# Second recurrence: the second expert layer three steps behind, first in a tile's first step, and the tile's input added over four steps

**Profiler page.** The page is one execution under the profiler, slowest core; times in us unless marked ns, Lnnn a source line. Parts: engine busy times, 40 slices in busy tenths (PEclk is TensorE's granted clock), DMA queues, the critical chain, the costliest instruction groups (busy, mean ns, idle before and its releaser), DMA issues.

```text
span 1227.9 us, 59075 instructions
## 1 busy us (share of the span) xinstructions
PE 1103.5 (90%) x24226; PEld 996.7 (81%) x24226; DVE 983.9 (80%) x5029; ACT 627.2 (51%) x3088; POOL 0.2 (0%) x4
## 2 busy tenths in 40 slices
PE   5889888988898889887469999999999999999996
PEld 5778777877787777776358998899899899999986
DVE  4688888888888888888878878877887877777779
ACT  2444444444444444443346666666666666666674
POOL 0000000000000000000000000000000000000000
PEclk9999999999999999999999999999999999999999
DMA  5100000000000000000000000000000000000002
GB/s 190 29 15 26 26 26 13 26 26 26 13 26 26 26 13 26 26 22 5 20 3 3 3 3 3 3 3 3 4 3 3 3 3 3 3 3 3 3 3 70
DMA packets 10081, 22.48 MB, mean 18 GB/s; under 512 B 1976, under 2 KB 4160, under 8 KB 9920
## 3 DMA queue, kind: packets, MB, share of 16 engines
q1 hardware_dynamic: 9920, 20.22, 5.6%
HBM read 18.12 MB, written 2.10 MB: 16 GB/s over the span
## 4 chain that ended last, share of the span: by engine, by line
PE 76%; DVE 14%; ACT 5%; issue 3%; DMA 1%; SPq 0%; DVEq 0%; ACTq 0%
PE bank L314 25%; PE bank L473 15%; PE bank L482 14%; PE bank L292 9%; PE bank L443 6%; PE bank L437 6%; DVE hs L762 4%; ACT pre L609 4%; DVE pre L773 1%; DVE rh_hi L879 1%; DVE X L1187 1%; DVE X L957 1%; PE bank L359 1%; DVE X L895 1%; DMA pre<-in_ident 1%
## 5 line engine op out<-in xcount | busy, mean ns | idle before, releaser
L473 PE MATMUL bank<-early,Sh 128*128 128x128 f16 x2272 | 234.0, 220 | 4.6 <-DVE early L987 4.6
L482 PE MATMUL bank<-Sh,early 128*128 128x256 f16 x1136 | 231.1, 273 | 5.0 <-DVE early L1044 4.9
L314 PE MATMUL bank<-hs,early 128*128 128x8 f16 x4096 | 186.9, 169 | 53.6 <-DVE hs L762 50.9
L314 PEld LDWEIGHTS bank<-hs,early 128*128 128x128 f16 x4096 | 149.0, 105 | 93.9 <-DVE hs L762 89.7
L473 PE MATMUL bank<-early,Sl 128*128 128x128 f16 x1136 | 204.9, 220 | 0.0
L473 PEld LDWEIGHTS bank<-early,Sh 128*128 128x128 f16 x2272 | 182.8, 98 | 6.7 <-DVE early L987 6.4
L678 ACT ACTIVATE early<-bank,eb1s 128x128 f32<-128x128 f32 x568 | 170.6, 356 | 10.6 <-PE bank L473 5.7
L437 PE MATMUL bank<-h_parts,Sl 128*128 128x8 f16 x3072 | 151.9, 167 | 19.8 <-DVE h_parts L1023 19.4
L437 PEld LDWEIGHTS bank<-h_parts,Sl 128*128 128x128 f16 x3072 | 119.1, 97 | 51.1 <-DVE h_parts L1023 38.2
L482 PE MATMUL bank<-Sl,early 128*128 128x256 f16 x568 | 155.1, 273 | 0.0
L650 ACT ACTIVATE stage<-fg_sum 128x32 f32<-128x32 f32 x256 | 59.3, 232 | 165.6 <-DVE fg_sum L1007 165.5
(11 more groups left out here) (149 smaller groups left out, 2320.0 us busy)
## 6 DMA issues: line engine op xcount, KB each, us to landing
stage<-in_split SPq DMA_DIRECT2D x32, 384.0 KB, 3.2
X<-in_xT SPq DMA_DIRECT2D x4, 512.0 KB, 8.8
out<-rows_last SPq DMA_DIRECT2D x16, 128.0 KB, 2.4
pre<-in_w SPq DMA_DIRECT2D x1, 768.0 KB, 4.3
pre<-in_c SPq DMA_DIRECT2D x1, 768.0 KB, 6.7
pre<-in_u SPq DMA_DIRECT2D x1, 768.0 KB, 7.5
early<-in_eb SPq DMA_DIRECT2D x1, 640.0 KB, 3.8
stage<-in_split SPq DMA_DIRECT2D x1, 256.0 KB, 3.5
```

The lines of the kernel that those rows point to most:

```text
L314: last = nc.tensor.matmul(psum[:, m, :], w[:, gate, k, m * P:(m + 1) * P], a[:, k * B:(k + 1) * B], start=False, stop=False, skip_group_ch ...
L473: last = nc.tensor.matmul(out_, w[:, m, cols], x[:, h, k, :], start=k == 0 and n == 0, stop=k == K - 1 and n == 2)
L482: last = nc.tensor.matmul(acc, part[:, t % 2, j, :], w[:, m, f * D:(f + 1) * D], start=f == 0 and n == 0, stop=False, skip_group_check=True)
```

**Timings so far.**

| what | value |
|---|---|
| time, median of 3 runs | 1228.86 us (1227.91 to 1230.06) |
| the profiled execution: its time, its span | 1229.94 us, 1227.9 us |
| TensorE busy | 1103.5 us (90%) |
| VectorE busy | 983.9 us (80%) |
| ScalarE busy | 627.2 us (51%) |
| matmuls of the first expert layer (L473), 128x128, on the chain that ended last | 15% |
| matmuls of the second expert layer (L482), 128x256, on the chain that ended last | 14% |
| granted TensorE clock over the span | 0.998 |
| distance between starts of consecutive matmuls in the second recurrence: projection, up, down | 0.03, 0.055, 0.11 us |

**Computes.**

```python
def step(carry, xp_t):                      # third layer, x = x + hs
    c, h = carry
    gates = xp_t + h @ Wr
    f, o, g = jnp.split(gates, 3, axis=-1)
    sf = jax.nn.sigmoid(f)
    c_new = c * sf + (1.0 - sf) * jnp.tanh(g)
    h_new = jax.nn.sigmoid(o) * jnp.tanh(c_new)
    return ((c_new, h_new), h_new)
...
for e in range(E):                          # fourth layer, E = 4, x = x + this
    h = jax.nn.gelu(context_c @ ew1[e] + eb1[e], approximate=True)
    y = h @ ew2[e] + eb2[e]
    out = out + w_be[:, e][:, None, None] * mask[e][None, :, None] * y
shared = jax.nn.gelu(context_c @ sw1 + sb1, approximate=True) @ sw2 + sb2
return out + shared
```

**Change tried.** The second layer of a step's blocks is computed three steps later instead of two, with three slots instead of two for the hidden parts `Gh` and `Gl`; the step t=T does two steps' blocks, after which the distance is two again. In a tile's first step `down` stands before `up`. The four matmuls that add the tile's input are done one each in the blocks f=0, 2, 4 and 6 of the shared network. The eviction of a finished network (`finished_rows`) comes one step later.

```diff
--- before.py
+++ after.py
@@ -121,10 +121,10 @@
         late = early[:, :, :].rearrange("p i n -> p (i n)").bitcast(F32)
 
         G = late[:, 0:2 * MAX_BLOCKS * TC].rearrange("p (c j n) -> p c j n", c=2, n=TC)
-        Gh, Gl = (late[:, a * MAX_BLOCKS * TC:(a + 1) * MAX_BLOCKS * TC].bitcast(F16)
-                  .rearrange("p (c j n) -> p c j n", c=2, n=TC) for a in (2, 3))
-
-        x3_parts = late[:, 4 * MAX_BLOCKS * TC:4 * MAX_BLOCKS * TC + 2 * K * TC].bitcast(F16)\
+        Gh, Gl = (late[:, a * MAX_BLOCKS * TC // 2:(a + 3) * MAX_BLOCKS * TC // 2].bitcast(F16)
+                  .rearrange("p (c j n) -> p c j n", c=3, n=TC) for a in (4, 7))
+
+        x3_parts = late[:, 5 * MAX_BLOCKS * TC:5 * MAX_BLOCKS * TC + 2 * K * TC].bitcast(F16)\
             .rearrange("p (i h k n) -> p i h k n", i=2, h=2, k=K)
 
         Sh, Sl = sb("Sh", [P, SPLIT], F16), sb("Sl", [P, SPLIT], F16)
@@ -326,9 +326,16 @@
 
         ups = lambda t: max(0, min(t, LAST_UP) - FIRST_UP + 1)
 
+        def downs_at(t):
+
+            behind = [t - 3] if t < T else [T - 3, T - 2] if t == T else [t - 2]
+            return [s for s in behind if s >= FIRST_UP]
+
         def finished_at(t):
 
-            return [(q, m) for q, m, f in blocks_at(t - 3) if f == FC - 1]
+            return [(q, m) for s in downs_at(t - 1) for q, m, f in blocks_at(s) if f == FC - 1]
+
+        last_down = lambda t: ups(max(downs_at(t), default=0))
 
         def after(engine, signal, count):
 
@@ -479,14 +486,13 @@
 
                 acc = bank[5 + q % 2][:, 0:D]
                 for n, (part, w) in enumerate(((Gh, E2h), (Gh, E2l), (Gl, E2h))):
-                    last = nc.tensor.matmul(acc, part[:, t % 2, j, :], w[:, m, f * D:(f + 1) * D],
+                    last = nc.tensor.matmul(acc, part[:, t % 3, j, :], w[:, m, f * D:(f + 1) * D],
                                             start=f == 0 and n == 0, stop=False, skip_group_check=True)
-                if m == 0 and f == 0:
-
-                    for k in range(K):
-                        for h in range(2):
-                            last = nc.tensor.matmul(acc[:, k * P:(k + 1) * P], x[:, h, k, :], I64[:, :],
-                                                    start=False, stop=False, skip_group_check=True)
+                if m == 0 and f % 2 == 0:
+
+                    k, h = divmod(f // 2, 2)
+                    last = nc.tensor.matmul(acc[:, k * P:(k + 1) * P], x[:, h, k, :], I64[:, :],
+                                            start=False, stop=False, skip_group_check=True)
                 return last
 
             def step3_up(t):
@@ -502,12 +508,12 @@
 
             def step3_down(t):
 
-                if t > FIRST_UP + 1:
-                    pe.wait_ge(gl_ready, ups(t - 2))
-                    for j, (q, m, f) in enumerate(blocks_at(t - 2)):
+                for s in downs_at(t):
+                    pe.wait_ge(gl_ready, ups(s))
+                    for j, (q, m, f) in enumerate(blocks_at(s)):
                         if f == 0:
                             after(pe, y_ready, q - 1)
-                        last = down(t - 2, j, q, m, f, x3_of(t - 2))
+                        last = down(s, j, q, m, f, x3_of(s))
                     last.then_inc(down_done, 1)
 
             def time_products():
@@ -537,8 +543,12 @@
                 if t == TS:
                     time_products()
                 if t >= FIRST_UP:
+                    first = (t - FIRST_UP) % TS == 0
+                    if first:
+                        step3_down(t)
                     step3_up(t)
-                    step3_down(t)
+                    if not first:
+                        step3_down(t)
             for t in range(T, LAST_UP + 3):
                 if t == T + ROUTED:
                     token_weights()
@@ -687,8 +697,8 @@
             def hidden_high(t):
                 n = len(blocks_at(t))
                 act.wait_ge(gelu_ready, ups(t))
-                act.wait_ge(down_done, ups(t) - 2)
-                nc.scalar.activation(Gh[:, t % 2, 0:n, :], G[:, t % 2, 0:n, :], ACT.Identity).then_inc(gh_ready, 1)
+                act.wait_ge(down_done, ups(t) - 3)
+                nc.scalar.activation(Gh[:, t % 3, 0:n, :], G[:, t % 2, 0:n, :], ACT.Identity).then_inc(gh_ready, 1)
 
             act.wait_ge(x3_added, T)
             x3_high(T - CH)
@@ -1034,21 +1044,21 @@
 
                 n = len(blocks_at(t))
                 dve.wait_ge(gelu_ready, ups(t))
-                after(dve, down_done, ups(t) - 2)
-                nc.vector.tensor_copy(Gh[:, t % 2, 0:n, :], G[:, t % 2, 0:n, :]).then_inc(gh_ready, 1)
+                after(dve, down_done, ups(t) - 3)
+                nc.vector.tensor_copy(Gh[:, t % 3, 0:n, :], G[:, t % 2, 0:n, :]).then_inc(gh_ready, 1)
 
             def hidden_low(t):
 
                 n = len(blocks_at(t))
                 dve.wait_ge(gh_ready, ups(t))
-                nc.vector.tensor_tensor(Gl[:, t % 2, 0:n, :], G[:, t % 2, 0:n, :], Gh[:, t % 2, 0:n, :], ALU.subtract)\
+                nc.vector.tensor_tensor(Gl[:, t % 3, 0:n, :], G[:, t % 2, 0:n, :], Gh[:, t % 3, 0:n, :], ALU.subtract)\
                     .then_inc(gl_ready, 1)
 
             def finished_rows(t):
 
                 for q, m in finished_at(t):
                     i = NETS[q][0]
-                    dve.wait_ge(down_done, ups(t - 3))
+                    dve.wait_ge(down_done, last_down(t - 1))
                     src, bias = bank[5 + q % 2][:, 0:D], eb2b[:, m, :]
                     if m == 0:
                         dst, src, bias = X[:, :, i * TC:(i + 1) * TC], halves(src), halves(bias)
```

**Forecast.** TensorE was taken as the bound almost everywhere in the second recurrence, so only idle time could be won. Terms -6.3, -2.2, -0.4, +1.6 and +0.6 sum to -6.7 us: 1222.0 us, range 1218.5 to 1225.5.

**Outcome.** The kernel now needs 0.78% less time.

The changed kernel takes 1219.32 us (median of 4 runs, 1218.91 to 1219.74), the kernel before 1228.87 us (4 runs). The ratio is 0.9922 with a 95% interval of 0.9905 to 0.9939, so 9.6 us (7.5 to 11.7) faster.

The account below looks back on a forecast made before the run.

Parts of the forecast that it names:

- The spread additions: Second recurrence: spreading the input's four matmuls fills some slack, -0.4 us.
- The wait: Tile's first step, TensorE: 0.45 us lost before the first up matmul vanish; fourteen tiles gain, -6.3 us.
- The forecast's rival: First steps: later gelu and shifted evictions hold ScalarE's gate tanh 0.05 us every step, 12 us, about 1234 us; slower 0.03.
- Evening the load: Five-network tiles: about 13 steps without projections and with 2+2 blocks, each losing 0.17 us to the recurrence, vanish: -2.2 us.
- TensorE as the bound almost everywhere: Second recurrence: matmuls of consecutive steps follow without idle time, a two-block step with projections taking about 2.15 us.
- The evictions one step later: Finished rows partly move from u=7 to u=0: scan 0.15 us later, 18 times, less 0.06 won at u=7: +1.6 us.
- The tail: End of the kernel: one two-block second layer moves there from the latency-bound start, +0.6 us.
- the start: Start of the expert layers: taken as latency-bound, so no win counted for the two-block second layer that leaves it.

**Why the prediction was right.**

**The outcome and its main cause.** The forecast was 1222.0 us (1218.5 to 1225.5) for a kernel that took 1228.87; it took 1219.32. The main cause is the order of a tile's first step: TensorE stood idle 0.45 us there, until VectorE had made the low half of the tile's input, and now does the second layer in that time. With this one edit alone the kernel wins 6.1 us, and the first step of all 14 later tiles falls by 0.46 to 0.47 us; with everything but this edit it wins 3.1 us. The spread additions alone win 1.9 us and the third step of distance alone 1.5 us; the three add up to 9.5 us against 9.6 measured, closer than their intervals of 1 to 2 us would promise.

**The wait (forecast 6.3 us).** Right in mechanism and size: 14 times 0.47, less 0.05 in the step behind each, is 5.9 us by the steps' times. The reason why it wasn't given back was read off the rows of before: the recurrence of that step was done almost exactly when TensorE would arrive without the wait. Some 0.03 of the 0.05 us that the next step gives back can be seen: with the order alone changed it begins at the recurrence's pace, and the high weights' matmuls, which need the state's low half, start 0.29 us after the low weights' (809.92 to 810.21), in the kernel before 0.26 (813.88 to 814.14). The forecast's rival, that a later gelu holds ScalarE's gate tanh by 0.05 us in every step, did not happen: in every step from 33 to 254 that tanh starts 0.25 to 0.27 us after VectorE's sum of the gates, in the kernel before and in the changed one.

**Evening the load (forecast 2.2 us).** Right in direction, mis-sized. By the steps' times it is about 4 us: with the distance alone the six tiles of five networks win 4.7 us, of which some 0.6 are a second-layer block put off in two of them and paid for later. The forecast counted 13 steps with 2+2 blocks (two of the first layer, two of the second) and without projections, at 0.17 us; each such step gives 0.21 to 0.23 together with the 3+3 step behind it. Left out was that the high weights of that next step wait once more, for the state's low half, and that about half of the pairs with projections win 0.05 us too. The rows of the kernel before show such a pair, a step that begins without a wait (1085.40) and one that begins at the recurrence's pace (1087.50):

```profile
1085.30 0.27 PE L482 MATMUL bank<-Sh,early 128*128 128x256 f16 x1
...
1085.40 0.39 PE L437 MATMUL bank<-h_parts,Sl 128*128 128x8 f16 x10
...
1085.66 0.34 PE L443 MATMUL bank<-h_parts,Sh 128*128 128x16 f16 x8
...
1087.22 0.27 PE L482 MATMUL bank<-Sh,early 128*128 128x256 f16 x1
...
1087.27 0.18 DVE L1023 SCALAR_TENSOR_TENSOR h_parts<-gz,tcell 128x16 f16<-128x16 f32 x1
...
1087.50 0.41 PE L437 MATMUL bank<-h_parts,Sl 128*128 128x8 f16 x10
1087.57 0.17 DVE L1029 TENSOR_TENSOR h_parts<-stage,h_parts 128x16 f16<-128x16 f32 x1
...
1087.80 0.36 PE L443 MATMUL bank<-h_parts,Sh 128*128 128x16 f16 x8
```

The reader is to see two idle times: 0.28 us between 1087.22 and 1087.50 where 0.11 would do, and then 0.30 us from the low weights' matmuls to the high ones, which need the state's low half (L1029), where it is 0.26 in the other step. With five blocks in every step TensorE arrives later than the recurrence, and both vanish: two steps of 2.10 and 2.65 us become 2.25 and 2.26 (without projections), two of 2.10 and 2.82 become 2.43 and 2.44 (with them).

**The spread additions (forecast 0.4 us).** Too small: 1.2 us by the steps' times, 1.9 us (0.6 to 3.0) by the runs. In a tile of four networks the recurrence's 2.15 us hides most of the additions when each step has one, but not four at once: spread alone, the steps of 2.38 and 2.10 us become 2.21 and 2.16. The forecast started from TensorE as the bound almost everywhere, and so saw little slack for them. For tiles of four networks that start is wrong: their steps with and without projections take the same 2.14 to 2.15 us, though the former hold six more matmuls of 0.03 us: with them TensorE and the recurrence are about level, without them the recurrence sets the pace.

**The evictions one step later (forecast a loss of 1.6 us).** The loss was 2.6 us: 0.14 us in each of two steps of nine tiles. The 0.15 us for the state addition and the eviction in one step were right, the win of 0.06 us in the steps that they left (u=7) wasn't there: with the distance alone those steps keep their 2.15 us within 0.01. VectorE's rows of a step with u=0 in a tile of four networks, first the kernel before, then the changed one:

```profile
722.38 0.22 DVE L1007 TENSOR_REDUCE fg_sum<-bank 128x32 f32<-128x64 f32 x1
...
722.63 0.28 DVE L999 SCALAR_TENSOR_TENSOR X<-stage,X 128x128 f32<-128x128 f32 x1
...
723.02 0.29 DVE L1017 TENSOR_TENSOR_SCAN stage<-stage 128x64 f32<-128x64 f32 x1
```

```profile
719.07 0.23 DVE L1017 TENSOR_REDUCE fg_sum<-bank 128x32 f32<-128x64 f32 x1
...
719.33 0.28 DVE L1009 SCALAR_TENSOR_TENSOR X<-stage,X 128x128 f32<-128x128 f32 x1
...
719.52 0.41 DVE L1067 SCALAR_TENSOR_TENSOR X<-bank,early 128x256 f32<-128x256 f32 x1
...
719.86 0.28 DVE L1027 TENSOR_TENSOR_SCAN stage<-stage 128x64 f32<-128x64 f32 x1
```

From the gates' sum to the scan it is 0.64 us with one spare operation and 0.79 with both. The scan waits for ScalarE's two tanh's of the gates in any case. In a step with u=7 it starts 0.64 us after the sum with the 0.42 us eviction in between and, once that has moved away, 0.64 us after it too: one operation of up to 0.42 us there costs nothing, and taking it away gives nothing.

**The tail (forecast 0.6 us more).** Right: 0.64 us with the distance alone. One step's second layer is now done behind the last step of the recurrence. The 0.91 us of the changed kernel's profiled execution hold something else: its last nine matmuls ran at half rate, 0.19 to 0.21 us apart, where with the distance alone they ran 0.11 us apart; in both TensorE had waited 3.0 us before them. This differs between executions: with the order alone changed, where these instructions are those of before, most of the nine ran 0.21 us apart too, and the tail took 0.24 us more than in the kernel before. Two of these matmuls in the changed kernel, and two with the distance alone:

```profile
1212.86 0.42 PE L489 MATMUL bank<-Sl,early 128*128 128x256 f16 x1
1213.07 0.42 PE L489 MATMUL bank<-Sh,early 128*128 128x256 f16 x1
```

```profile
1220.48 0.27 PE L489 MATMUL bank<-Sl,early 128*128 128x256 f16 x1
1220.59 0.27 PE L489 MATMUL bank<-Sh,early 128*128 128x256 f16 x1
```

**The margin that stays.** The forecast's terms add up to 6.7 us won. Measured one by one by the steps' times they are 5.9 for the wait, 4.0 for the evened load, 1.2 for the additions, less 2.6 for the evictions and 0.6 for the tail: 7.9 us. Two wins were larger than forecast, one was smaller and the loss was larger; that these cancel in part, so that the total is nearer than its terms, is luck. The spans of the two profiled executions differ by 10.7 us: 1.1 in the first half, which the change doesn't touch, 1.65 in steps 19 and 20, the third and fourth with expert layers, and 8.0 in the rest; the runs differ by 9.6 (7.5 to 11.7).

The forecast put nothing for steps 19 and 20: it called the start, from which a second layer moves away, bound by a latency. In five of the seven traces TensorE still runs at half rate when step 19 begins, so that its wide matmuls take twice their time. The moment at which it comes back varies from execution to execution. In the kernel before it came back only after that step's second layer, and the step took 3.94 us; with the order alone changed, the same matmuls in the same step ran at full rate, and it took 2.38. So a part of the 1.65 us is the profiled execution's luck. Another part is the change's: with the third step of distance, step 19 has no second layer, and in the three kernels with it the step took 2.15 to 2.24 us, however late the rate came back, against 2.38 to 3.94 in the four without. Step 20, which keeps a second layer, took up to 2.85. How much of the 9.6 us this makes on the average is open.

**What to carry to other kernels.**

Where an engine works through its instructions in order and a periodic wait stands ahead of work that is ready, put the ready work first, and check with the trace that the recurrence behind it is no later than the engine would be: this one edit of order gave two thirds of the win, without a third slot. Evening the load wins where light steps are bound by a latency and heavy ones by the engine; look at it step by step, since a mean over steps shows neither. Shifting work by a step moves its companions too: here the evictions met another spare operation on VectorE, and that gave back 2.6 us.

**What the runs showed of the hardware.**

TensorE ran at half rate, 1.2 GHz, when the expert layers began, whichever clock the record shows. TensorE's rows of the kernel before in step 19, at whose time its record says 1.00 (windows: us, busy us and instructions of each engine, granted clock, DMA share, GB/s), and the changed kernel's record:

```profile
640.92 0.31 PE L473 MATMUL bank<-early,Sl 128*128 128x128 f16 x1
641.03 0.31 PE L473 MATMUL bank<-early,Sh 128*128 128x128 f16 x1
641.13 0.42 PE L482 MATMUL bank<-Sh,early 128*128 128x256 f16 x1
641.35 0.42 PE L482 MATMUL bank<-Sl,early 128*128 128x256 f16 x1
```

```profile
640.00:645.00 5.00, 5.00 (x72) 4.48 (x69) 2.29 (x12) 2.41 (x14) 0.00 (x0) 1.00 0.01 3
```

```profile
300.00:570.00 270.00, 238.44 (x5609) 210.64 (x5606) 226.54 (x1273) 115.84 (x552) 0.00 (x0) 0.50 0.08 22
...
635.00:640.00 5.00, 5.00 (x91) 4.87 (x89) 3.44 (x18) 2.98 (x16) 0.00 (x0) 0.50 0.00 2
640.00:641.00 1.00, 1.00 (x35) 1.00 (x34) 0.77 (x5) 0.70 (x3) 0.00 (x0) 0.73 0.00 0
641.00:645.00 4.00, 4.00 (x94) 3.80 (x90) 2.97 (x16) 2.60 (x14) 0.00 (x0) 1.00 0.02 4
```

The starts are 0.11 us apart for 128x128 and 0.21 to 0.22 for 128x256, twice the 0.055 and 0.11 of the later steps, while the record of this execution says 1.00. The record of the changed kernel's profiled execution says 0.50 up to about 640.5 us, with TensorE busy for 238 of 270 us from 300 to 570 us, and 1.00 from 641 on. The changed kernel's four runs had recorded means of 0.744, 0.998, 0.745 and 0.998 and took 1219.19, 1218.91, 1219.74 and 1219.44 us: the difference is in the record, not in the time. So for this kernel the distance between starts is what tells the rate.

The Trainium skill (TensorE: Matmul & The Clock Gate, Wait — 56ns, not 53.3ns?) gives 106.7 ns from start to start at 128 columns while the array is cold and 55.6 ns once warm; these traces agree, with 0.11 and 0.055 us. Its caveats on the clock's trace events (same page, Seeing it yourself) call them unreliable on trn2, which these records bear out.

In seven traces with nearly the same instructions up to there, the last matmul of the expert layers at half rate started between 4.6 us (the order alone changed) and 9.3 us (everything but the order) after the start of step 17, in which these layers begin. Steps 19 and 20 took from 4.47 to 6.12 us together, by this moment and by what they hold: with the rate back at 7.3 us in the changed kernel it was 4.47 us, with 7.6 us in the two kernels whose additions are spread and whose second layer is two steps behind, 5.29 and 5.34.
